# Two pairs of waits exchanged in the recurrent loop of a four-layer graph network

**Trace summary.** The page is one execution under the profiler, slowest core; times in us unless marked ns, Lnnn a source line. Parts: engine busy times, 40 slices in busy tenths (PEclk is TensorE's granted clock), DMA queues, the critical chain, the costliest instruction groups (busy, mean ns, idle before and its releaser), DMA issues. The chain is left out here.

```text
span 3571.3 us, 122686 instructions
## 1 busy us (share of the span) xinstructions
PE 2845.4 (80%) x44164; PEld 2032.0 (57%) x44164; DVE 2064.7 (58%) x10857; ACT 1154.8 (32%) x5313; POOL 999.1 (28%) x1406
## 2 busy tenths in 40 slices
PE   8798677777777777777576697469997978997985
PEld 6555577777777777777433333245554644554653
DVE  4476666666666666666554544225654554654562
ACT  0133344444444444444222233101114631112651
POOL 0265000000000000000073000017863527882530
PEclk9899555555555555555598655786777986876997
DMA  0233000000000000000052000003321223331210
GB/s 11 85 103 91 1 0 0 0 0 0 0 0 0 0 0 0 0 0 0 18 161 80 18 0 12 23 28 88 91 77 37 61 62 90 92 91 29 60 42 8
DMA packets 121110, 130.09 MB, mean 36 GB/s; under 512 B 74403, under 2 KB 93015, under 8 KB 120551
## 3 DMA queue, kind: packets, MB, share of 16 engines
q0 software_dynamic: 87040, 87.83, 9.2%
q1 hardware_dynamic: 31714, 37.24, 3.5%
q10 hardware_dynamic: 2306, 4.41, 0.3%
HBM read 124.83 MB, written 3.84 MB: 36 GB/s over the span
## 5 line engine op out<-in xcount | busy, mean ns | idle before, releaser
L673 PE MATMUL lstm_ps_b<-lstm_h_hi,lstm_w_rec 128*128 128x1 f16 x7584 | 390.5, 167 | 285.8 <-DVE lstm_h_hi L774 285.8
L673 PEld LDWEIGHTS lstm_ps_b<-lstm_h_hi,lstm_w_rec 128*128 128x128 f16 x7584 | 300.2, 105 | 337.7 <-DVE lstm_h_hi L774 337.7
L819 POOL TENSOR_TENSOR l_h_all<-lstm_o_scaled,lstm_tanh_c 128x2 f32 x632 | 124.5, 197 | 1276.7 <-DVE lstm_h_hi L774 1276.7
L763 DVE SCALAR_TENSOR_TENSOR lstm_terms_a<-lstm_acted_a 128x4 f32<-128x4 f32 x632 | 103.3, 164 | 403.4 <-ACT lstm_acted_a L725 403.4
L673 PE MATMUL lstm_ps_a<-lstm_h_hi,lstm_w_rec 128*128 128x1 f16 x7584 | 334.4, 167 | 0.0
L725 ACT ACTIVATE lstm_acted_a<-lstm_ps_a 128x6 f32<-128x6 f32 x632 | 111.2, 176 | 653.6 <-PE lstm_ps_a L681 653.6
L673 PEld LDWEIGHTS lstm_ps_a<-lstm_h_hi,lstm_w_rec 128*128 128x128 f16 x7584 | 295.9, 105 | 0.0
L1698 POOL DMA_INDIRECT mess_rows<-table,mess_index x170 | 215.6, 1268 | 249.2 <-DVE mess_index L1786 233.8
L778 DVE SCALAR_TENSOR_TENSOR lstm_h_lo<-lstm_tanh_c,lstm_o_scaled,lstm_h_hi 128x1 f16<-128x1 f32 x1264 | 274.5, 217 | 0.0
L1409 POOL DMA_INDIRECT scores_left<-table,scores_index x170 | 210.8, 1240 | 190.6 <-DVE scores_index L1497 151.0
L1411 POOL DMA_INDIRECT scores_right<-table_r,scores_index x170 | 209.7, 1234 | 51.8 <-issue 37.8
(11 more groups left out here) (375 smaller groups left out, 8151.8 us busy)
## 6 DMA issues: line engine op xcount, KB each, us to landing
gin_attr<-edge_attr SPq DMA_DIRECT2D x85, 125.0 KB
sums_dst_row<-dst_row SPq DMA_DIRECT2D x17, 312.5 KB, 3.5
sums_prev_row<-prev_row SPq DMA_DIRECT2D x17, 312.5 KB, 4.4
scores_attr<-small_attr_t SPq DMA_DIRECT2D x170, 15.6 KB, 2.6
scores_left<-table,scores_index POOLq DMA_INDIRECT x170, 4.2
scores_right<-table_r,scores_index POOLq DMA_INDIRECT x170, 3.9
mess_rows<-table,mess_index POOLq DMA_INDIRECT x170, 4.1
sums_rows<-x_table,sums_index POOLq DMA_INDIRECT x85
```

What stands on the lines that cost most here:

```text
L673: ins = pe.matmul(out[:, at:at + 1], w_rec[:, k, part, m:m + P], h_hi[:, before, k:k + 1], start=False, stop=False, skip_group_check=True)
L763: return dve.scalar_tensor_tensor(out=terms[:], in0=acted[:, 0:2, :], scalar=1.0, in1=acted[:, 2:4, :], op0=ALU.add, op1=ALU.mult)
L819: pool.tensor_tensor(mem.h_all[:, :, bass.ds(t + u, 1)].rearrange("p k one -> p (k one)"), o_scaled[:, u, 0:3:2], tanh_c[:, u, 0:3:2], ALU ...
```

**Timings so far.**

| what | value |
| --- | --- |
| median of 3 runs | 3565.4 us (3558.13 to 3572.44) |
| the profiled execution | 3573.11 us, span 3571.3 us |
| busy, TensorE / VectorE / ScalarE / GpSimd | 2845.4 / 2064.7 / 1154.8 / 999.1 us |
| the products of the high parts (line 774) | 1264 instructions, mean 159 ns, 200.9 us |
| they run from / to | 389.1 us / 1746.1 us |

**Reference program.**

```python
def lstm_unbatched(x, Wih, Whh, bih, bhh):
    xW = x @ Wih.T + (bih + bhh)
    def step(carry, xt):
        h, c = carry
        gates = xt + h @ Whh.T
        i, f, g, o = jnp.split(gates, 4)
        c = jax.nn.sigmoid(f) * c + jax.nn.sigmoid(i) * jnp.tanh(g)
        h = jax.nn.sigmoid(o) * jnp.tanh(c)
        return ((h, c), h)
    ...
agg = jax.ops.segment_sum(x[src], dst, num_segments=N_NODES)
h = jax.nn.relu(agg @ W_gcn.T + b_gcn)
z = lstm_unbatched(h, Wih_e, Whh_e, bih_e, bhh_e)
out = lstm_unbatched(z, Wih_d, Whh_d, bih_d, bhh_d)
```

**Modification.** At both products the wait for the tanh of the cell now stands ahead of the wait for the scaled output gate. A constant is added that nothing uses; it moves the line numbers by one.

```diff
+APART = 8
...
                     cell_of(acted_b, terms_b).then_inc(b_cell, 1)
+                    dve.wait_ge(a_tanh_c, n)
                     dve.wait_ge(oa_scaled, n)
-                    dve.wait_ge(a_tanh_c, n)
                     state(h_hi[:, even, 0:1], a).then_inc(a_hi, 1)
...
                     state_lo(h_lo[:, even, 0:1], a, h_hi[:, even, 0:1]).then_inc(a_lo, 1)
+                    dve.wait_ge(b_tanh_c, n)
                     dve.wait_ge(ob_scaled, n)
-                    dve.wait_ge(b_tanh_c, n)
                     state(h_hi[:, even, 1:2], b).then_inc(b_hi, 1)
```

**Effect.** Slower: a run takes 0.73% more time than it did.

The kernel after takes 3590.93 us (median of 6 runs, 3580.59 to 3596.79) against 3562.68 us (3557.63 to 3572.44) for the kernel before in the same runs: ratio 1.0073, 95% interval 1.0051 to 1.0095. It is slower by 28 us; the time forecast was 3587 us, the range 3550 to 3602 us.

What follows compares the result with a forecast made beforehand. The recurrent loop was taken as bound by a chain through VectorE, TensorE and ScalarE, 632 times, not by a busy engine. +25 us at the a product, less some 2 us in eighth steps, gave 3587 us, range 3550 to 3602.

Steps and rivals of the forecast that it cites:

- The position in the pair has the price: At the a product, the wait named second costs some 0.07 us more; also seen ahead of the gate terms.
- the other reading: At the a product, the scaled gate named last releases after an ordinary 0.03 us: 19 us back, 3546 us; faster 0.15.
- Nothing at the product of the other half, b: The b product loses nothing: it starts 0.39 us after the a product, paced by instructions between, its waits over.
- one term: At the a product, start moves from 1201.77 to about 1201.815: 0.045 us in seven of eight steps, 553 x 0.045 = +25 us.

**Why the prediction was right, and where its sum was off.**

**The main cause.** VectorE's product that makes the high part of state a waits for two results, the tanh of the cell and the scaled output gate. The one whose wait is named second releases the product about 0.07 us later than an ordinary wait would. Before, that was the tanh of the cell, which ends 0.05 us ahead of the scaled gate; after, it is the scaled gate, the later of the two. So the product starts 0.27 us after the scaling starts instead of 0.22 to 0.23, TensorE waits 311.9 us for the high parts instead of 285.8, and the loop of 632 steps takes 1382.4 us instead of 1356.6. The kernel is 28 us slower (3590.93 us against 3562.68, ratio 1.0073).

**The position in the pair has the price: held.** The prediction had read this from two places of the trace before: the product started 0.11 us after the end of the tanh, whose wait is named second, and in one step of eight VectorE stood idle 0.07 us longer before the first instruction of the step, the gate terms of a, which has a second wait there. On that first instruction a wait that was satisfied long ago was then added in 474 further steps. Named ahead of the late wait, that for the gate tanh, it cost 0.07 to 0.08 us in each of them (3597.39 us against 3564.18 in the same runs); named behind it, it cost nothing (3562.54 us). This also settles the other reading, by which the second wait is a check that follows and the exchange would have given 19 us back: a check behind the late wait is free.

The records of the traces show the instruction that does it; the printed views leave it out. In each of the 632 steps a semaphore instruction, which does nothing but wait, stands on VectorE ahead of the a product. It waits for the tanh of the cell in the kernel before and for the scaled gate in the kernel after, each time the wait named second. It starts 0.036 to 0.038 us after the end of that result, about as an ordinary release, and the product starts 0.066 us after it in both kernels. Of these 0.066 us the semaphore instruction itself lasts 0.021; what the rest goes to is not shown.

The Trainium skill, "Perfetto Trace Analysis", section "Identifying Dependency Chains", says that an instruction that waits on several engines may have separate semaphore instructions put ahead of it for the further conditions. The counts agree: 474 added pairs made 123160 instructions out of 122686.

**The tanh by itself is not late.** The 0.11 us behind the tanh could also have been a delay of the tanh alone, pair or not. With one semaphore for both inputs, and so a single wait, the product started 0.03 us after the later end, where it had started 0.06 us after the scaled gate's and 0.11 us after the tanh's. That form took 3548.14 us (ratio 0.9961), so the kernel before was paying for its pair too, only less.

**Nothing at the product of the other half, b: held.** With the waits exchanged only there the kernel took 3563.13 us (ratio 1.0001) and the loop 1356.6 us as before; with those of a alone the kernel took 3586.03 us, the whole loss. Ahead of the b product stand three other VectorE instructions, and it starts 0.39 to 0.40 us after the a product with either order.

**The size: one term a little small.** The sum was 553 ordinary steps (632 less one in eight) at 0.045 us less about 2 us in the other 79, +23 us; on the 3565.4 us of the kernel before that is 3588, where 3587 was forecast. The measured step is 0.05 us longer, 2.19 us after and 2.14 before. The release after the end of the scaled gate came out as reckoned, at 0.104 us. What the term had a little wrong is where the product stood before: 0.053 us behind that end by the records of the trace, where the printed hundredths of one step gave 0.06. In the other 79 steps, where the scaled gate is early, the product stands 0.28 us after the start of the tanh instead of 0.31, 79 x 0.03 = 2.4 us gained; 553 x 0.05 = 27.7 us less that is 25.3 us, and the loop shows 25.8. The 2 us between that and the 28 of the whole kernel lie within the interval of the measurement.

**What to carry to other kernels.**

Where one instruction waits for two results, name the wait for the one that comes later first: the one named second was seen some 0.07 us after its time here, and when it is the earlier of the two that is partly or wholly hidden. Read from the timeline which result ends last, on the instruction that the chain hangs on; at the b product, whose turn came later than its inputs, the order was free. In a loop of hundreds of short steps, a pair of waits on the chain is worth folding into one semaphore that both producers count up, which gave 15 us here (3548.14 us against 3563.54). This is safe only where neither producer can count its next step before the other has counted this one; here the next step of both hangs on the product itself.

**What was not expected of the hardware.**

A semaphore counted up by two instead of one was not free. In a first form of the kernel with one semaphore at the a product (3548.82 us) the gate tanh counted by two, so that one number served both waits. It started 0.06 to 0.07 us later after TensorE, and VectorE's idle time before the gate terms grew from 403.4 us in sum to 436.9 us. The records of the trace show why: ScalarE has 632 semaphore instructions that the other kernels lack, one in each step, which takes the gate tanh's own wait for TensorE and starts 0.062 us ahead of the gate tanh. That kernel has 123239 instructions against 122686 for the form in which the gate tanh counts by one; the difference, 553, is these 632 less 79 pairs ahead of the gate terms that it does without. Why counting by two splits the wait off is not shown.

The second pair of the kernel before, ahead of the gate terms, stands in every fourth step, but costs its 0.07 us only in every eighth. By the records of the trace a register instruction between the two waits takes the first of them in the other steps, 79 times, so that no semaphore instruction is needed there. In the kernel that counts the gate tanh by two a register instruction does so in both places, and VectorE's idle time is 0.69 to 0.70 us in all eight steps, with no step 0.07 us above the rest.
